# State-space stage: input as stationary operand, Toeplitz tiles as moving operand, loads of eight channels into two buffers

**Profiler page.** One profiled execution on the slowest core, in us unless ns is written; L12 is line 12 of the kernel. 1 busy time (PEld: TensorE's weight loads), 2 busy tenths in 40 slices (PEclk: granted clock), 3 DMA queues, 4 the chain that ended last, 5 costly groups with the idle time before them and its releaser, 6 DMA issues. The chain is left out here.

```text
span 6249.7 us, 158738 instructions
## 1 busy us (share of the span) xinstructions
PE 5029.6 (80%) x66752; PEld 3081.7 (49%) x66752; DVE 4284.4 (69%) x6410; ACT 2321.7 (37%) x3185; POOL 3091.4 (49%) x1867
## 2 busy tenths in 40 slices
PE   4899699979997999799889988998496766852567
PEld 2556345545454545455445544554395554631345
DVE  4455299959994999599869976997401564524995
ACT  1444255525552544355435543554100332210232
POOL 4730077727772777277637754775130224764111
PEclk9999899989998999899999999999655786765665
DMA  3000000000000000000000000000140221233000
GB/s 109 1 4 2 27 9 12 7 26 10 10 7 25 11 9 7 26 10 11 8 24 9 11 21 12 10 10 22 68 173 27 64 58 42 66 93 66 1 1 14
DMA packets 224949, 175.51 MB, mean 28 GB/s; under 512 B 127625, under 2 KB 196248, under 8 KB 222616
## 3 DMA queue, kind: packets, MB, share of 16 engines
q1 hardware_dynamic: 198136, 127.81, 7.1%
q0 software_dynamic: 25856, 34.30, 2.2%
q10 hardware_dynamic: 288, 3.34, 0.1%
HBM read 103.01 MB, written 50.96 MB: 25 GB/s over the span
## 5 line engine op out<-in xcount | busy, mean ns | idle before, releaser
L1180 POOL TENSOR_TENSOR Lrn<-Lss,Lmhalf 128x16 f32<-128x16 f32 x384 | 1119.6, 2916 | 534.1 <-DVE Lss L1096 534.1
L936 PE MATMUL LpsT<-Luw,LxsT 128*32 128x512 f32 x6144 | 822.4, 606 | 59.6 <-issue 35.8
L1186 POOL TENSOR_TENSOR Lra<-Lra,Lrn 128x1024 f32<-128x1024 f32 x384 | 730.9, 1903 | 45.4 <-POOL Lrn L1180 30.4
L1027 ACT ACTIVATE LU<-LpsT 128x512 f32<-128x512 f32 x768 | 456.8, 595 | 541.2 <-PE LpsT L936 541.1
L1092 DVE TENSOR_REDUCE Lss<-Lsq 128x16 f32<-128x1024 f32 x384 | 466.4, 1215 | 153.5 <-ACT Lsq L1023 151.0
L1198 POOL TENSOR_TENSOR Lpr<-Lpr,Lrden 128x1024 f32<-128x1024 f32 x192 | 365.2, 1902 | 284.5 <-DVE Lrden L1158 284.5
L1114 DVE TENSOR_TENSOR Lra<-Lra,Lrb 128x1024 f32<-128x1024 f32 x384 | 468.7, 1220 | 6.5
L924 PE MATMUL LpsK<-Lwqk,LxsT 128*128 128x512 f32 x768 | 400.0, 645 | 46.2 <-ACT LkT L1044 32.9
L957 PE MATMUL LpsU<-LkT,LqT 64*32 64x64 f32 x24576 | 425.1, 219 | 0.0
L924 PE MATMUL LpsQ<-Lwqk,LxsT 128*128 128x512 f32 x768 | 390.4, 632 | 36.8 <-ACT LqT L1032 15.6
L969 PEld LDWEIGHTS LpsO<-LU,LPT 128*32 128x32 f32 x12288 | 346.9, 111 | 141.2 <-issue 109.0
(11 more groups left out here) (584 smaller groups left out, 10430.8 us busy)
## 6 DMA issues: line engine op xcount, KB each, us to landing
Rtoep<-Kernels SPq DMA_DIRECT2D x8, 4096.0 KB, 14.0
Lwqk<-L_ffn_Wqkv SPq DMA_DIRECT2D x7, 1024.0 KB, 5.1
Lxs<-XF SPq DMA_DIRECT2D x50, 128.0 KB
Lxs<-XF SPq DMA_DIRECT2D x50, 127.0 KB
LxsA<-LXA SPq DMA_DIRECT2D x48, 128.0 KB
LxsA<-LXA SPq DMA_DIRECT2D x48, 127.0 KB
BySlot<-L_ffn_c_empty SPq DMA_DIRECT2D x1, 5152.0 KB, 32.9
Cxb<-BySlot SPq DMA_DIRECT2D x16, 322.0 KB, 3.2
```

Of the source, the lines that this page charges most:

```text
L936: m = nc.tensor.matmul(psT[32 * q:32 * q + 32, :], xsT[:, par, j, 32 * n:32 * n + 32], uw[:, q, :, :], start=True, stop=True, tile_positio ...
L1027: nc.scalar.activation(U[:, j, n, :], psT[:], ACT.Copy).then_inc(S["u_copied"], 1)
L1180: nc.gpsimd.tensor_tensor(rn[:, 16 * s:16 * s + 16], ss[:, 16 * s:16 * s + 16], mhalf[:, 16 * s:16 * s + 16], ALU.pow).then_inc(S["rn_read ...
L1186: nc.gpsimd.tensor_tensor(A, A, bcast(rn[:, 16 * s:16 * s + 16], 2, LD), ALU.mult).then_inc(S[nrm], 1)
```

**Timings so far.**

| | before |
|---|---|
| median time | 6240.76 us |
| profiled execution, its time | 6251.55 us |
| its span | 6249.7 us |
| mean granted TensorE clock over the span | 0.868 of full speed |
| busy: PE / DVE / ACT / POOL | 80% / 69% / 37% / 49% |
| L234, convolution matmuls (two records each) | 1024 records, 218.6 us busy |
| loads of Toeplitz tiles | 8 of 4,096 KB, the first issued at 4512.4 us |
| the stage's first small load issued | 4508.3 us |
| the stage's matmuls in the loop over batches | 4747 to 4866 us |

**Task.**

```python
def step(h, x_t):
    h = jnp.einsum('dnm,bdm->bdn', A, h) + Bm[None] * x_t[..., None]
    y_t = jnp.einsum('dn,bdn->bd', Cm, h) + Dm * x_t
    return (h, y_t)
_, y = jax.lax.scan(step, h0, jnp.swapaxes(x, 0, 1))
y = jnp.swapaxes(y, 0, 1)
y = _layernorm(y, ln_w, ln_b)
y = jax.nn.gelu(y, approximate=False)
y = y @ W_out.T + b_out
return x + y
...
x = x + _L1_attn_ref(xn, ...) + _L1_ffn_ref(xn, ...)
```

**Modification.** The operands of the convolution change places: XF is first copied to xj (per channel 7 blocks of 8 batches, three of them zero), and 32 columns of it are the stationary operand; the 128 columns of a Toeplitz block are the moving one. Four channels go to the four 32-column parts of the array (tile_position), and the four lags add up in PSUM. The result has batches and blocks on the partitions, so ScalarE copies it to Z, TensorE transposes it and VectorE writes it to Y. The Toeplitz loads bring 8 channels each (16 loads) into two buffers, the first two issued at the stage's start. The loop over batches is unrolled with double buffers, the bias of the projection is one matmul of 512 columns, and the addition of XF is one instruction at the start. The hardware loops and the separate setup block are gone.

```diff
-        GD = 16
-        toep = sb("toep", [P, 2, GD, SEQ])
+        GD, LD, SLOT = 4, 8, 2
+        NG = P // GD
+        toep = sb("toep", [P, SLOT, LD, SEQ])
+        xj = sb("xj", [P, D, 7 * B])
+        Z = sb("Z", [P, 2, 512])
         Y = sb("Y", [P, 32, D])
-        wo = sb("wo", [P, D]); bo = sb("bo", [1, D]); ones1 = sb("ones1", [1, P]); lnp = sb("lnp", [P, 2]); flip = sb("flip", [P, P])
-        st = sb("st", [P, 4, 6]); mv = sb("mv", [P, 4, 2]); ve = sb("ve", [P, 4]); rs = sb("rs", [P, 4]); mh = sb("mh", [P, 4])
-        xn4 = sb("xn4", [P, 4, D]); gT = sb("gT", [P, 512])
-        conv = ps("conv", [P, 2, 512]); psT = ps("psT", [P, 512]); psO = ps("psO", [P, 512])
...
+        conv = ps("conv", [P, 2, 512]); psZ = ps("psZ", [P, 2, 512]); psT = ps("psT", [P, 2, 512]); psO = ps("psO", [P, 2, 512])
...
+                def load(i):
+                    if i >= SLOT:
+                        sp.wait_ge(S["conv_done"], 2 * (i - SLOT + 1))
+                    src = bass.AP(scratch.tensor, i * (LD * 640), [[1, P], [640, LD], [1, SEQ]])
+                    sp.dma_start(toep[:, i % SLOT], src).then_inc(S["toep_loaded%d" % (i % SLOT)], 16)
+
+                for i in range(SLOT):
+                    load(i)
                 L = S["loaded"]
                 sp.dma_start(wo[:], w["W_outT"]).then_inc(L, 16)
-                sp.dma_start(bo[:], w["b_out"].unsqueeze(0)).then_inc(L, 16)
+                for j in range(4):
+                    sp.dma_start(bo[:, j, :], w["b_out"].unsqueeze(0)).then_inc(L, 16)
...
-                with sp.Fori(0, P // GD // 2) as i:
-                    for slot in range(2):
-
-                        sp.wait_ge(S["conv_done"], 2 * i + (slot + 1))
-
-                        src = bass.AP(scratch.tensor, (2 * i + slot) * (GD * 640), [[1, P], [640, GD], [1, SEQ]])
-                        sp.dma_start(toep[:, slot], src).then_inc(S["toep_loaded%d" % slot], 16)
+                sp.wait_ge(L, 128)
+
...
-                with pe.Fori(0, P // GD // 2) as i:
-                    for slot in range(2):
-                        pe.wait_ge(S["toep_loaded%d" % slot], i * 16 + 16)
-                        pe.wait_ge(S["conv_copied"], 2 * i + (slot + 1))
-                        for k in range(GD):
-                            o4 = conv[:, slot, k * 32:k * 32 + 32].rearrange("p (b j) -> p b j", b=B)
-                            for lag in range(4):
-                                m = nc.tensor.matmul(o4[:, :, lag:4], taps(slot, k, lag), XF[:, :, 1:5 - lag, (2 * i + slot) * GD + k], start=(lag == 0), stop=True, skip_group_check=True)
-                        m.then_inc(S["conv_done"], 1)
...
+                def taps(i, q, lag):
+                    return toep[:, i // 2 % SLOT, GD * (i % 2) + q, SEQ - P - lag * P:SEQ - lag * P]
+
+                def convolve(i):
+                    n = i // 4
+                    if i % 2 == 0:
+                        pe.wait_ge(S["toep_loaded%d" % (i // 2 % SLOT)], 16 * (i // 2 // SLOT) + 16)
+                    if i % 4 == 0 and n >= 2:
+                        pe.wait_ge(S["z_kept"], n - 1)
+                    for lag in range(4):
+                        for q in range(GD):
+                            m = nc.tensor.matmul(conv[32 * q:32 * q + 32, n % 2, (i % 4) * P:(i % 4 + 1) * P], xj[:, GD * i + q, B * (3 - lag):B * (7 - lag)], taps(i, q, lag),
+                                                 start=(lag == 0), stop=(lag == 3), skip_group_check=True, tile_position=(0, 32 * q))
+                    m.then_inc(S["conv_done"], 1)
+
+                def turn_z(n):
+                    pe.wait_ge(S["z_kept"], n + 1)
+                    if n >= 2:
+                        pe.wait_ge(S["y_kept"], n - 1)
+                    for k in range(4):
+                        m = nc.tensor.transpose(psZ[:, n % 2, k * P:(k + 1) * P], Z[:, n % 2, k * P:(k + 1) * P], ident[:])
+                    m.then_inc(S["z_turned"], 1)
+
+                def turn_y(b):
+                    pe.wait_ge(S["xhat"], b + 1)
+                    if b >= 2:
+                        pe.wait_ge(S["gelu"], b - 1)
+                    for j in range(4):
+                        m = nc.tensor.matmul(psT[:, b % 2, j * P:(j + 1) * P], xn4[:, b % 2, j, :], flip[:], start=True, stop=True)
+                    m.then_inc(S["turned"], 1)
+
+                def project(b):
+                    if b >= 2:
+                        pe.wait_ge(S["added"], b)
+                    nc.tensor.matmul(psO[:, b % 2, :], ones1[:], bo[:].rearrange("p j c -> p (j c)"), start=True, stop=False, skip_group_check=True)
                     pe.wait_ge(S["gelu"], b + 1)
                     for j in range(4):
-                        m = nc.tensor.matmul(psT[:, j * P:(j + 1) * P], xn4[:, j, :], flip[:], start=True, stop=True)
-                    m.then_inc(S["turned"], 1)
-                    pe.wait_ge(S["added"], 2 * b + 1)
-                    for j in range(4):
-                        o = psO[:, j * P:(j + 1) * P]
-                        nc.tensor.matmul(o, ones1[:], bo[:], start=True, stop=False)
-                        m = nc.tensor.matmul(o, gT[:, j * P:(j + 1) * P], wo[:], start=False, stop=True)
+                        m = nc.tensor.matmul(psO[:, b % 2, j * P:(j + 1) * P], gT[:, b % 2, j * P:(j + 1) * P], wo[:], start=False, stop=True, skip_group_check=True)
                     m.then_inc(S["out"], 1)
+
+                pe.wait_ge(S["xj_ready"], 1)
+                for i in range(NG):
+                    convolve(i)
+                    if i % 4 == 1 and i > 4:
+                        turn_z(i // 4 - 1)
+                turn_z(NG // 4 - 1)
+                pe.wait_ge(S["loaded"], 128)
+                pe.wait_ge(S["set"], 2)
+                turn_y(0)
+                for b in range(B):
+                    if b + 1 < B:
+                        turn_y(b + 1)
+                    project(b)
+
...
+                for n in range(NG // 4):
+                    act.wait_ge(S["conv_done"], 4 * n + 4)
+                    if n >= 2:
+                        act.wait_ge(S["z_turned"], n - 1)
+                    nc.scalar.activation(Z[:, n % 2, :], conv[:, n % 2, :], ACT.Copy).then_inc(S["z_kept"], 1)
+                act.wait_ge(S["loaded"], 128)
+                for b in range(B):
+                    act.wait_ge(S["turned"], b + 1)
+                    if b >= 2:
+                        act.wait_ge(S["out"], b - 1)
+                    nc.scalar.activation(gT[:, b % 2, :], psT[:, b % 2, :], ACT.Gelu, bias=lnp[:, 1:2], scale=lnp[:, 0:1]).then_inc(S["gelu"], 1)
+
...
+                nc.vector.memset(xj[:, :, 0:3 * B], 0.0)
+                for j in range(4):
+                    m = nc.vector.tensor_copy(xj[:, :, B * (3 + j):B * (4 + j)], XF[:, :, 1 + j, :].rearrange("p b c -> p c b"))
+                m.then_inc(S["xj_ready"], 1)
+                nc.vector.memset(ones1[:], 1.0).then_inc(S["set"], 1)
+                nc.vector.tensor_tensor(Xv, XF[:, :, 1:5, :], Xv, ALU.add).then_inc(S["added"], 1)
+                v.wait_ge(S["added"], 1)
+
+                def keep_y(n):
+                    v.wait_ge(S["z_turned"], n + 1)
+                    src = psZ[:, n % 2, :].rearrange("p (c j b) -> p c j b", j=4, b=B)
+                    nc.vector.tensor_copy(Y[:].rearrange("p (b j) c -> p c j b", b=B)[:, 16 * n:16 * n + 16], src).then_inc(S["y_kept"], 1)
+
+                def moments(b):
                     for j in range(4):
-                        m = nc.vector.bn_stats(st[:, j, :], Yv[:, b, j, :])
+                        m = nc.vector.bn_stats(st[:, b % 2, j, :], Yv[:, b, j, :])
                     m.then_inc(S["bn"], 1)
                     v.wait_ge(S["bn"], b + 1)
-                    v.sem_inc(S["passed"], 1)
+                    if b >= 2:
+                        v.wait_ge(S["xhat"], b - 1)
                     for j in range(4):
-                        m = nc.vector.bn_aggr(mv[:, j, :], st[:, j, :])
+                        m = nc.vector.bn_aggr(mv[:, b % 2, j, :], st[:, b % 2, j, :])
                     m.then_inc(S["aggr"], 1)
                     v.wait_ge(S["aggr"], b + 1)
+                    nc.vector.tensor_scalar(ve[:, b % 2], mv[:, b % 2, :, 1], 1e-5, None, ALU.add).then_inc(S["eps"], 1)
+
...
+                def normalise(b):
                     v.wait_ge(S["rstd"], b + 1)
-                    nc.vector.tensor_scalar(ve[:], mv[:, :, 1], 1e-5, None, ALU.add).then_inc(S["eps"], 1)
-                    v.wait_ge(S["rstd"], b + 2)
-                    v.wait_ge(S["turned"], b + 1)
+                    if b >= 2:
+                        v.wait_ge(S["turned"], b - 1)
                     for j in range(4):
-                        m = nc.vector.tensor_scalar(xn4[:, j, :], Yv[:, b, j, :], mv[:, j, 0:1], rs[:, j:j + 1], ALU.subtract, ALU.mult)
+                        m = nc.vector.tensor_scalar(xn4[:, b % 2, j, :], Yv[:, b, j, :], mv[:, b % 2, j, 0:1], rs[:, b % 2, j:j + 1], ALU.subtract, ALU.mult)
```

(67 more changed lines are left out.)

**After the run.** Faster: a run takes 2.8% less time than it did.

The changed kernel takes 6074.84 us (median of 4 runs, 6073.74 to 6076.93), the kernel before, run beside it, 6248.29 us (median of 4, 6240.58 to 6257.54). The ratio is 0.9718, with a 95% interval of 0.9701 to 0.9734: faster by 2.8%. The profiled execution after took 6073.74 us with a span of 6070.6 us, 179.1 us less than the span before.

What follows compares the result with a forecast made beforehand. The prediction took DMA to bound the new convolution (119 us gained) and an overlapped cycle to shorten the loop over batches (38 us gained): 6240.8 - 157 = 6084 us, forecast as 6080 us, range 6050 to 6110.

Steps and rivals of the forecast that it cites:

- The convolution becomes bound by DMA, and Y is complete near 4628 us: Convolution: DMA replaces TensorE as bound; Y written near 4628 us, not 4747, 119 us gained.
- 104 us of pure transfer: Convolution's DMA: 92 us for the Toeplitz tiles and 12 us for token sends sharing the engines.
- 5 us for gaps: Convolution's loads: 5 us added to the transfer time for gaps with two buffers of eight channels.
- just about hides: Convolution's loads: each waits for the roughly 4 us convolution two loads earlier, claimed nearly hidden behind the other load.
- TensorE takes about 61 us for the matmuls and 17 for the transposes: Convolution on TensorE: 512 logical matmuls at 0.12 us, about 61 us, plus 32 new transposes, 17 us.
- The half clock: Convolution on TensorE: half clock assumed, 0.12 us per logical matmul against 0.062 at nearly full clock.
- the flip: Step after normalise in the loop over batches, priced at 16.6/8 = 2.1 us.
- The loop over batches goes from 119 to 81 us: Loop over batches: a serial chain of 119 us becomes an overlapped cycle, 81 us, 38 us gained.
- The new cycle: Loop over batches: normalise, flip, projection, add and next moments, about 9.7 us where it was 14.7.
- 8 x 9.7 + 3: Loop over batches: a cycle of about 9.7 us per batch plus 3 us of filling, so 81 us.
- The stages behind are unchanged: Everything after the loop over batches: claimed unchanged.
- The strongest way to a slower kernel: Convolution: four parts do not overlap, 512 matmuls take 266 us, kernel near 6250 us; chance of slower 0.02.

**Why the prediction was right, and which of its terms were off.**

The forecast was 6080 us (range 6050 to 6110) from a sum of 6084; the kernel takes 6074.84. The mechanism was right, four terms were mis-sized, and in the convolution they nearly cancelled. That the time came so close is in part luck: the forecast took 157 us off a median of 6240.8, but the kernel before, run beside the new one, took 6248.29, and the gain was 173.5 us (178.9 between the profiled executions).

The main cause: with 32 columns of input as stationary operand and four channels at once in the four 32-column parts of the array, TensorE needs 49.8 us for the convolution where it needed 218.6. With only the old operands put back into the changed kernel, it took 6180.57 us, and the stretch from the stage's start to the complete Y 227.8 us in place of 117.7: 110.1 of the stage's 178.9 us. With the same matmuls ordered part after part most of this gain stayed: the stretch took 135.5 us and the kernel 6098.47, though 8 channels took TensorE 4.33 us at full clock in place of 1.96.

- The convolution becomes bound by DMA, and Y is complete near 4628 us: it was complete at 4624.1 (the loads starting 1.6 us earlier than supposed), 117.7 us after the start, and with 14 of 16 loads left out 49.7 us after it (kernel 6041.1 us). That the loads bound it was right. How was not: the sum took 104 us of pure transfer, read from the DMA share, and 5 us for gaps. With three Toeplitz buffers in place of two (kernel 6056.33 us) the middle of the convolution ran at 391 GB/s, at which the 37.95 MB of tiles and tokens take 97 us, and two buffers cost 117.7 - 105.2 = 12.5 us more than three. By this estimate one term was 7 us too large, the other 7.5 too small. The step that failed is that with two buffers a load's wait for its buffer "just about hides" behind the other load.
- TensorE takes about 61 us for the matmuls and 17 for the transposes: it took 49.8 and 6.3. The half clock was carried over, but 0.72 was granted on average, and a transpose stands as one record where the flip, from which it was priced, stands as two. It cost nothing, since TensorE does not bound this stretch. Nor did idle gaps bring the clock, as the prediction supposed they might: with the loads left out TensorE had no gap and was granted 1.00, with four buffers of four channels it had gaps and was granted 0.56.
- The loop over batches goes from 119 to 81 us: it went from 128.2 to 70.3. The stretch before was cut at 4866 us, while the last batch ended at 4874.25, and a batch before takes 15.87 us, not the 14.7 of the sum. These are the table loads of two batches of the kernel before:

```profile
4769.39 1.28 ACT L258 ACT_TABLE_LOAD   x1 [13.79 <-PE RpsT L240]
...
4785.26 1.28 ACT L258 ACT_TABLE_LOAD   x1 [13.79 <-PE RpsT L240]
```

  The loop is the largest error, 57.9 us gained for 38. The new cycle was nearly right: 9.7 us forecast, 9.29 measured, as the timeline of the changed kernel shows (adds at 4644.01 and 4653.30):

```profile
4644.01 0.69 DVE L325 TENSOR_TENSOR X<-RpsO,X 128x512 f32<-128x512 f32 x1 [6.18 <-PE RpsO L254]
4644.62 0.86 DVE L304 BATCH_NORM_STATS2 Rst<-RY 128x6 f32<-128x128 f32 x4
...
4646.01 1.12 DVE L320 TENSOR_SCALAR Rxn<-RY,Rmv,Rrs 128x128 f32<-128x128 f32 x4
...
4647.18 2.08 PE L245 MATMUL RpsT<-Rflip,Rxn 128*128 128x128 f32 x8 [3.21 <-DVE Rxn L320]
4649.19 2.07 PE L251 MATMUL RpsO<-Rbo,Rones 1*128 1x512 f32 x2
...
4651.19 2.08 PE L254 MATMUL RpsO<-Rwo,RgT 128*128 128x128 f32 x8
4653.30 0.69 DVE L325 TENSOR_TENSOR X<-RpsO,X 128x512 f32<-128x512 f32 x1 [6.17 <-PE RpsO L254]
```

- But not every batch costs a cycle: five do. The first add comes 10.6 us after Y is complete, at a granted clock of 0.68 where the cycles had 0.51, and the last two follow after 7.9 and 4.0 us (4681.18, 4689.07, 4693.08), as no moments are left. 8 x 9.7 + 3 charged both ends in full. With the loop made serial again, and its four small bias matmuls back, the kernel took 6106.35 us and the loop 108.4: overlap and the single bias matmul give 38.1 us, and the once loaded GELU table and the hoisted addition most of the other 19.8.
- The stages behind are unchanged: they took 1374.5 us before and 1376.2 after.
- The strongest way to a slower kernel, no overlap of the four parts and 0.52 us for each matmul, did not come; and the part-by-part order, which is nearest to it, ended at 6098 and not near 6250 us. Even there a matmul took 83.8/512 = 0.16 us of TensorE and not 0.52; the granted clock was 0.81, and what else made it short is not told apart.

**What to carry to other kernels.**

When matmuls of 8 and of 32 moving columns on a full stationary tile take nearly the same time, exchange the operands, give independent problems to the 32-column parts, and issue them in turn; the transposes this needs cost TensorE 6.3 us here against 169 us saved. A bound that moves to DMA brings a new question, how much stays under way while a buffer is in use: read the GB/s against the best that the same transfers reach, not the busy share, and try more buffers of fewer channels where SBUF is short: four of four channels came within 1.7 us of three of eight, with two thirds of the bytes. Before pricing a loop, measure it from its first input to the next stage's first instruction, and price its first and last rounds by themselves.

**What the runs showed of the hardware that was not expected.**

- The busy share of the DMA engines read 0.97 at 338 GB/s and 1.05 at 391: between these two it says almost nothing of the 14% of the rate that is missing. The Trainium skill, in DMA: Bandwidth & Descriptors, Specifications, gives about 358 GB/s for one core's HBM traffic; here the measurement decides, and it is 391 over 84 us with three Toeplitz buffers (reads from DRAM, rows shifted by one element, with the token writes).
- Busy time alone did not bring the clock: with 128-column stationary tiles and 8 to 32 moving columns TensorE was busy 218.5 of 219 us at a granted clock of 0.50, and with 32-column stationary tiles and 128 moving columns 27.0 of 27 us at 1.00 (with 14 of 16 loads left out, transposes included). In the changed kernel, with waits of 2 to 6 us between groups, it was 0.72. That is a part of the exchange's gain on TensorE: at half clock 8 channels take 3.65 us, at full clock 1.96, before 13.7 (218.6 / 16).
- The rolled loop, with one function on ScalarE, ran a table load in every round, eight times 1.28 us; the unrolled loop ran it once, also when its batches were made serial again.
